# Attention over a masked graph: the projection of the values is moved behind the first units of macro 3

## The chip, the cores and the metric

The kernel runs on one core of a Trainium2 chip. The metric is the device time of one execution in microseconds (us). Five engines work side by side: TensorE (PE in the profile, its weight loads PEld), VectorE (DVE), ScalarE (ACT), GpSimd (POOL) and SyncE (SP, which here only issues transfers). They meet at semaphores.

## The reference

512 target rows attend to 512 neighbours with 8 heads of 16 values each, under an adjacency mask. The result is projected, added to x and normalised per row:

```
msg    = h_neigh[None] + E[edge_types]            # edge_types is adj, so E[1] where adj is 1
q      = (x   @ Wq.T + bq).reshape(512, 8, 16)
k      = (msg @ Wk.T + bk);  v = (msg @ Wv.T + bv)
scores = einsum('bhd,bnhd->bhn', q, k) / 4,  -1e9 where adj == 0
attn   = softmax(scores), 0 where adj == 0
out    = einsum('bhn,bnhd->bhd', attn, v) @ Wo.T + bo
return layernorm(x + out)
```

Where adj is 0 the weight is 0, so only msg with E[1] counts, and k and v are plain 512x128 matrices.

## The kernel before

**Tiling.** 128 target rows and 4 of the 8 heads make a *macro*; there are 8 (`MACROS`), macro m has rows `tile(m // 2)` and heads of half m % 2. Each head g of a macro lies in its own strip of 32 of the 128 partitions (`strip(g)`), so a matmul of one head uses 32 of TensorE's 128 rows, and those of different heads can run side by side. All of it is f32, which TensorE does in two instructions for each matmul.

**Stages of a macro.** (1) `units(m, heads)`, L547: scores with targets on the partitions, one matmul of 32x512 for each head, into a PSUM bank of `ps_u` (L534). (2) `unit_max`, L404, on VectorE: the masked row maximum, the *peak*, one instruction for each head (L420). (3) The peak becomes an extra row of q: by a small DMA for each head (L225), or for macros 0, 1 and 7 (`TURNED`) by `turn_peaks` on TensorE (L563) and `add_peaks` on VectorE (L432), which signals `shifted`. (4) `scores(m, heads)`, L594: scores again with neighbours on the partitions, less the peak, into `ps_s` (L607), 4 matmuls of 128 columns for each head. (5) `exp(m)` on ScalarE in the order of heads 2, 3, 0, 1 (L296). (6) The mask: by GpSimd (L262) for the heads in `POOL_HEADS` (3 and 1 for macro 0, 3 and 0 for macro 1), by VectorE (L439) for those in `DVE_HEADS`, and by TensorE ahead of the scores (`mask_scores`, L591) for the rest. (7) `values(m)`, L613: 16 matmuls with `v_ones` (values and a column of ones), all 128 rows, L627. (8) `copy_o` (L300, L459), then transposes, division, the output projection and the layernorm.

**Order on TensorE.** It is written out by hand from L680 on. After the projections of q and k and the units of macros 0 and 1 come the last projection of q (into `ps_s[0]`), the projection of v (L716 to L721, four matmuls of 128x128 over all rows, eight instructions, into `ps_s[1]`), `mask_scores(0)`, and then for p = 2 to 7: units(p, [0, 1]), scores(p-2, [2, 3]), units(p, [2, 3]), scores(p-2, [0, 1]), at p = 2 also `turn_peaks(1)`, from p = 3 on values(p-3), and mask_scores(p-1). At p = 3 `v_ready` is awaited ahead of values(0).

**Banks.** The four `ps_u` banks turn from macro to macro: `bank_of(m, g)`. `slot(m)` is the bank of head 0; `slot(2)` is `ps_u[1]`. It holds the units of head 0 of macro 2, after their maximum the turned peaks of macro 1, and then the unit of head 3 of macro 3. `unit_bank_free(3, 3)` waits for `shifted` to be 2.

**The values' path.** TensorE projects v (`v_proj`), ScalarE copies it to `v_sb` (`v_copied`, L332, ahead of `exp(0)`), GpSimd adds the bias into `v_ones` (`v_ready`, L253, ahead of its masks), TensorE uses it in values(0). `bank_free(0, 1)` (L584) waits for `v_copied`, since v lay in that bank. `mask_scores(0)` masks heads 2 and 0; for head 0 it waits for the third `q_act`, the copy at L329 of the last projection of q out of `ps_s[0]`.

**Order on ScalarE** around it: L329, L332, exp(0), mask_for_scores(1) (L288), mask_for_max(2) (L283), exp(1), copy_o(0), and so on. Engines other than TensorE do their instructions strictly as listed.

Of the kernel before, what the change touches and what calls it, by code (L numbers as in the profile page):

```python
# [10 lines left out]
ALU = mybir.AluOpType  # L11
ACT = mybir.ActivationFunctionType

P = 128
BT = BN = 512
D = 128
H = 8
DH = D // H
NT = BN // P
# [43 lines left out]
def attention_kernel(nc, kin, qin, vin, bv, adj, adj_t, out):  # L63
    with ExitStack() as ctx:
        def sb(name, shape, dt=F32):
            return ctx.enter_context(nc.sbuf_tensor(name, shape, dt))

        def psum(name, shape, dt=F32):
            return ctx.enter_context(nc.psum_tensor(name, shape, dt))

        def sem(name):
            return ctx.enter_context(nc.semaphore(name))

        ps_u = [psum(f"ps_u{g}", [P, BN]) for g in range(QUAD)]
        ps_s = [psum(f"ps_s{g}", [P, BN]) for g in range(QUAD)]
# [3 lines left out]
        vin_sb = sb("vin_sb", [P, 2 * D])  # L79
        bv_sb = sb("bv_sb", [P, D])  # L80
# [5 lines left out]
        msg = sb("msg", [P, BN])  # L86
# [6 lines left out]
        v_sb = sb("v_sb", [P, NT, D])  # L93
        v_ones = sb("v_ones", [P, NT, H, STRIP])
# [23 lines left out]
        vin_in, bv_in = sem("vin_in"), sem("bv_in")  # L118
# [6 lines left out]
        e_proj, k_proj, q_proj, v_proj = sem("e_proj"), sem("k_proj"), sem("q_proj"), sem("v_proj")  # L125
        k_act, k_dve, q_act, q_dve = sem("k_act"), sem("k_dve"), sem("q_act"), sem("q_dve")
        msg_ready, v_copied, v_ready, xb_ready = sem("msg_ready"), sem("v_copied"), sem("v_ready"), sem("xb_ready")
# [5 lines left out]
        peak_turned, shifted = sem("peak_turned"), sem("shifted")  # L133
# [20 lines left out]
        def q_bias(q):  # L154
            return qin_sb[:, QB + q:QB + q + 1]
# [7 lines left out]
        def tile(i):  # L163
            return slice(P * i, P * (i + 1))
# [9 lines left out]
        def slot(m):  # L174
            return bank_of(m, 0)
# [59 lines left out]
        @block.gpsimd  # L235
        def _(pool):
            nc.gpsimd.memset(ident32[:], 0.0).then_inc(zeroed, 1)
            nc.gpsimd.memset(ident[:], 0.0).then_inc(zeroed, 1)
            pool.wait_ge(zeroed, 2)
            for to in (ident32, ident):  # L240
                nc.gpsimd.affine_select(out=to[:], in_=to[:], compare_op=ALU.not_equal, fill=1.0,
                                        base=0, pattern=[[-1, P]], channel_multiplier=1).then_inc(consts_ready, 1)
            nc.gpsimd.memset(v_ones[:, :, :, DH:STRIP], 1.0).then_inc(ones_ready, 1)

            def mask_for_scores(i):
                nc.gpsimd.tensor_scalar(mask_t[:, :, tile(i)], adj_t_sb[:, :, tile(i)], 0.0, -BIG,  # L246
                                        ALU.is_equal, ALU.mult).then_inc(mask_t_ready[i], 1)

            pool.wait_ge(adj_t_in[0], 16)
            mask_for_scores(0)  # L250
            pool.wait_ge(bv_in, 16)
            pool.wait_ge(v_copied, 1)
            nc.gpsimd.tensor_tensor(v_ones[:, :, :, 0:DH], v_sb[:].rearrange("p t (h d) -> p t h d", h=H),  # L253
                                    bv_sb[:].rearrange("p (o h d) -> p o h d", o=1, h=H)
                                            .broadcast_to([P, NT, H, DH]),
                                    ALU.add).then_inc(v_ready, 1)

            def mask_probs(m, g):
                pool.wait_ge(adj_t_in[m // 4], 16)
                pool.wait_ge(exped, QUAD * m + HEADS.index(g) + 1)  # L260
                p = probs[:, m, g, :, :].bitcast(I32)
                nc.gpsimd.tensor_tensor(p, p, adj_t_sb[:, :, tile(m // 2)], ALU.mult).then_inc(pool_masked, 1)  # L262

            for m in range(MACROS):
                for g in POOL_HEADS[m]:
                    mask_probs(m, g)

        @block.scalar
        def _(act):
# [11 lines left out]
            def mask_for_max(i):  # L281
                act.wait_ge(adj_in[i], 16)
                nc.scalar.activation(mask_max[:, i, :], adj_sb[:, i, :], ACT.Copy, bias=-BIG,  # L283
                                     scale=BIG).then_inc(mask_ready, 1)
# [35 lines left out]
            for n, cols in enumerate(halves):  # L320
# [7 lines left out]
            act.wait_ge(q_proj, 4)  # L328
            nc.scalar.activation(q_sb[:, 1, P:BT], ps_s[0][:, 0:BT - P], ACT.Identity,  # L329
                                 bias=q_bias(1)).then_inc(q_act, 1)  # L330
            act.wait_ge(v_proj, 1)
            nc.scalar.activation(v_sb[:], ps_s[1][:].rearrange("p (t d) -> p t d", t=NT), ACT.Copy).then_inc(v_copied, 1)  # L332

            act.wait_ge(guard_ready, QUAD)
            for p in range(2, MACROS):
                exp(p - 2)
                if p >= 3:
                    copy_o(p - 3)
                if p == 2:
                    mask_for_scores(1)  # L340
                    mask_for_max(2)
                if p == 3:
                    nc.scalar.activation(xb[:], x_t, ACT.Identity, bias=qin_sb[:, QBO:QBO + 1]).then_inc(xb_ready, 1)
                if p == 4:
                    mask_for_scores(2)
                if p == 5:
                    mask_for_max(3)
                if p == 6:
                    mask_for_scores(3)
# [172 lines left out]
        def _(pe):  # L522
# [14 lines left out]
            def unit_bank_free(m, g):  # L537
                if m:
                    pe.wait_ge(unit_maxed[bank_user_ahead(m, g)], m)
                if m >= 2 and g == 3:  # L540

                    if m == 3:
                        pe.wait_ge(shifted, 2)
                    if m >= 4:
                        pe.wait_ge(o_copied[m - 4], 1)

            def units(m, heads):  # L547
                for g in heads:
                    unit_bank_free(m, g)
                    unit(m, g, slice(0, BN)).then_inc(unit_scored[g], 1)  # L550
# [19 lines left out]
            def bank_free(m, g):  # L570
                if m == LASTM:
                    if g == 2:
                        exp_done(m - 1, 2)
                    else:
                        for u in range(QUAD):
                            pe.wait_ge(unit_maxed[u], MACROS)
                        if g == 1:
                            pe.wait_ge(o_copied[4], 1)
                elif m and g in DVE_HEADS[m - 1]:
                    pe.wait_ge(dve_masked, done_by(DVE_HEADS, m - 1))  # L580
                elif m:
                    exp_done(m - 1, g)
                else:
                    pe.wait_ge([q_act, v_copied, q_act, q_act][g], [3, 1, 1, 2][g])  # L584

            def mask_scores(m):
                for g in HEADS:
# [6 lines left out]
            def scores(m, heads):  # L594
                q = m % 2
                if m in TURNED:
                    pe.wait_ge(shifted, TURNED.index(m) + 1)
                    shifted_q = qs[:, TURNED.index(m), :]
                else:
                    pe.wait_ge(peak_in[m], 16 * QUAD)  # L600
                    shifted_q = q_sb[:, q, tile(m // 2)]
                for g in heads:
                    if not by_pe(m, g):
                        bank_free(m, g)
                for t in range(NT):
                    for g in heads:
                        last = nc.tensor.matmul(score_bank(m, g)[:, tile(t)], k_sb[strip(g), q, tile(t)],  # L607
                                                shifted_q[strip(g), :], start=not by_pe(m, g), stop=True,
                                                skip_group_check=True)
                        if t == NT - 1:  # L610
                            last.then_inc(scored[g], 1)
# [101 lines left out]
                    turn_peaks(0)  # L713
            pe.wait_ge(shifted, 1)
            project_q(1, ps_s[0][:, 0:BT - P], slice(P, BT))
            pe.wait_ge(vin_in, 16)  # L716
            pe.wait_ge(msg_ready, 1)
            pe.wait_ge(k_act, 3)
            for t in range(NT):
                last = nc.tensor.matmul(ps_s[1][:, tile(t)], msg[:, tile(t)], vin_sb[:, 0:D], start=True, stop=True)  # L720
            last.then_inc(v_proj, 1)  # L721
            mask_scores(0)
            for p in range(2, MACROS):
                units(p, [0, 1])
                scores(p - 2, [2, 3])
                units(p, [2, 3])
                scores(p - 2, [0, 1])
                if p == 2:
                    turn_peaks(1)
                if p == 3:  # L730
                    pe.wait_ge(v_ready, 1)
                    pe.wait_ge(ones_ready, 1)
                if p == LASTM:
                    turn_o(0)
                if p >= 3:
                    values(p - 3)
                mask_scores(p - 1)
# [51 lines left out]
```

## Time and profile before

| | |
|---|---|
| median of 2 runs | 51.02 us (50.75 and 51.3) |
| the profiled execution | 50.08 us |
| its span, first to last instruction | 48.3 us |
| busy: PE, PEld | 43.0, 32.1 us |
| busy: DVE, ACT, POOL | 33.4, 31.6, 24.8 us |
| granted clock of TensorE | 1.0 in the mean over the span |

The profile is of one execution. The span is shorter than its time by 1.8 us of start and end. Busy time of TensorE counts from the start of a matmul to its modelled end, and matmuls of different heads overlap, so a busy TensorE can have rows that stand idle.

### The profile page before, as it was taken

What the parts mean: (1) busy time and instruction counts of PE and PEld (TensorE: products, weight loads), DVE (VectorE), ACT (ScalarE), POOL (GpSimd) and SP (SyncE); (2) the same over time, 40 slices, a digit from 0 to 9 for tenths busy, and PEclk for the clock granted to TensorE, in tenths of its full rate; (3) what the DMA queues carried; (4) which work ended last, traced back from release to release, by engine and by line L of the source; (5) the groups of instructions that cost most, each with busy time, mean ns of one, the idle gap of its engine ahead of it and who ended that gap; (6) DMA issues with size and microseconds to landing.
All of it is one profiled execution on the core that took longest, in us unless ns stands there. A gap on an engine that the chain in (4) does not pass through costs nothing.

```text
span 48.3 us, 1779 instructions
## 1 busy us (share of the span) xinstructions
PE 43.0 (89%) x685; PEld 32.1 (66%) x685; DVE 33.4 (69%) x116; ACT 31.6 (65%) x64; POOL 24.8 (51%) x27
## 2 busy tenths in 40 slices
PE   3989599999999999999999999999999999989000
PEld 1319577565787598698698697897848868846000
DVE  3405649979408998969989959999722893683930
ACT  0009917650637989969959949969359999484400
POOL 4800000870055794996947938939999991000000
PEclk9999999999999999999999999999999999999999
DMA  0499998797000011010010120110000000002111
GB/s 0 68 361 288 263 384 284 265 383 259 0 14 0 0 8 1 1 1 14 0 1 0 1 21 0 1 1 0 14 0 0 14 0 0 0 0 73 36 54 54
DMA packets 6231, 3.46 MB, mean 72 GB/s; under 512 B 3152, under 2 KB 5840, under 8 KB 6224
## 3 DMA queue, kind: packets, MB, share of 16 engines
q1 hardware_dynamic: 5360, 2.50, 19.4%
q10 hardware_dynamic: 864, 0.85, 5.4%
q8 instruction: 5, 0.08, 0.7%
q14 instruction: 2, 0.02, 0.1%
HBM read 3.08 MB, written 0.26 MB: 69 GB/s over the span
## 4 chain that ended last, share of the span: by engine, by line
PE 79%; DVE 6%; DMA 6%; ACT 2%; issue 1%
PE ps_s L607 22%; PE ps_u L534 16%; PE ps_u L627 11%; DMA qin_sb<-qin 6%; PE ps_s L531 5%; PE ps_s L627 4%; PE ps_s L591 4%; PE ps_s L528 4%; PE ps_s L720 2%; DVE y_sb L483 2%; DVE stats L471 2%; PE ps_u L563 2%; PE ps_u L653 1%; PE ps_u L658 1%; PE ps_u L641 1%
## 5 line engine op out<-in xcount | busy, mean ns | idle before, releaser
L420 DVE CUSTOM_DVE_ANT_0 masked<-ps_u,mask_max 128x512 bf16<-128x512 f32 x32 | 20.4, 687 | 4.5 <-issue 2.0
L262 POOL TENSOR_TENSOR probs<-probs,adj_t_sb 128x512 int32<-128x512 int32 x16 | 20.0, 1280 | 4.9 <-ACT probs L296 4.9
L534 PE MATMUL ps_u<-k_sb,q_sb 32*128 32x512 f32 (+1 forms) x80 | 16.2, 528 | 0.5 <-ACT k_sb L311 0.5
L296 ACT ACTIVATE probs<-ps_s 128x512 f32<-128x512 f32 x23 | 12.2, 598 | 4.0 <-PE ps_s L607 3.9
L607 PE MATMUL ps_s<-q_sb,k_sb 32*128 32x128 f32 x160 | 9.9, 281 | 0.0
L607 PEld LDWEIGHTS ps_s<-q_sb,k_sb 32*128 32x128 f32 x160 | 8.7, 186 | 0.2 <-issue 0.2
L534 PEld LDWEIGHTS ps_u<-k_sb,q_sb 32*128 32x128 f32 x80 | 6.1, 184 | 3.1 <-issue 2.6
L627 PE MATMUL ps_u<-probs,v_ones 128*32 128x128 f32 x160 | 5.4, 276 | 0.0
L246 POOL TENSOR_SCALAR mask_t<-adj_t_sb 128x512 bf16<-128x512 int32 x1 | 1.9, 1932 | 6.3 <-DMA adj_t_sb<-adj_t 6.3
L607 PE MATMUL ps_s<-qs,k_sb 32*128 32x128 f32 x72 | 5.2, 279 | 0.0
L607 PEld LDWEIGHTS ps_s<-qs,k_sb 32*128 32x128 f32 x72 | 4.6, 186 | 0.4 <-DVE qs L432 0.4
L439 DVE SCALAR_TENSOR_TENSOR probs<-mask_t,ps_s 128x512 f32<-128x512 bf16 x6 | 4.0, 685 | 1.0 <-ACT ps_s L296 0.9
L627 PEld LDWEIGHTS ps_u<-probs,v_ones 128*32 128x32 f32 x160 | 4.1, 109 | 0.7 <-issue 0.2
L278 ACT ACT_TABLE_LOAD x1 | 1.3, 1283 | 3.6 <-issue 3.6
L296 ACT ACTIVATE ps_s<-ps_s 128x512 f32<-128x512 f32 x6 | 3.5, 604 | 0.0
L525 PE MATMUL ps_u<-const-bfloat16-1.0 128*128 128x512 bf16 x6 | 2.7, 623 | 0.8 <-PEq L782 0.8
L627 PE MATMUL ps_s<-probs,v_ones 128*32 128x128 f32 x96 | 3.2, 275 | 0.0
L253 POOL TENSOR_TENSOR v_ones<-v_sb,bv_sb 128x512 f32<-128x512 f32 x1 | 1.3, 1263 | 3.3 <-ACT v_sb L332 3.3
L627 PEld LDWEIGHTS ps_s<-probs,v_ones 128*32 128x32 f32 x96 | 2.5, 109 | 0.4 <-ACT probs L296 0.2
L591 PE MATMUL ps_s<-mask_t,ident 128*128 128x512 bf16 x7 | 2.5, 386 | 0.0
L300 ACT ACTIVATE o_sb<-ps_u,guard 128x128 f32<-128x128 f32 x5 | 1.8, 369 | 0.6 <-PE ps_u L627 0.6
L283 ACT ACTIVATE mask_max<-adj_sb 128x512 bf16<-128x512 int32 x3 | 1.9, 633 | 0.4 <-DMA adj_sb<-adj 0.4
(89 smaller groups left out, 53.8 us busy)
## 6 DMA issues: line engine op xcount, KB each, us to landing
adj_t_sb<-adj_t SPq DMA_DIRECT2D x2, 512.0 KB, 7.4
adj_sb<-adj SPq DMA_DIRECT2D x3, 256.0 KB, 7.3
q_sb<-peak SPq DMA_DIRECT2D x20, 0.5 KB, 2.0
kin_sb<-kin ACTq DMA_DIRECT2D x1, 194.0 KB, 3.1
qin_sb<-qin ACTq DMA_DIRECT2D x1, 192.0 KB, 5.3
qin_sb<-qin SPq DMA_DIRECT2D x1, 129.5 KB, 2.9
kin_sb<-kin ACTq DMA_DIRECT2D x1, 128.0 KB, 3.3
kin_sb<-kin SPq DMA_DIRECT2D x1, 128.0 KB, 3.1
```

Of the source, the lines that this page charges most:

```text
L246: nc.gpsimd.tensor_scalar(mask_t[:, :, tile(i)], adj_t_sb[:, :, tile(i)], 0.0, -BIG, ALU.is_equal, ALU.mult).then_inc(mask_t_ready[i], 1)
L262: nc.gpsimd.tensor_tensor(p, p, adj_t_sb[:, :, tile(m // 2)], ALU.mult).then_inc(pool_masked, 1)
L296: nc.scalar.activation(to, s, ACT.Exp, scale=SCALE).then_inc(exped, 1)
L420: nc.vector.tensor_tensor_reduce(masked[:, g, :], bank_of(m, g)[:], mask_max[:, m // 2, :], 1.0, FLOOR, ALU.add, ALU.max, to).then_inc(uni ...
L439: nc.vector.scalar_tensor_tensor(probs[:, m, g, :, :], mask_t[:, :, tile(m // 2)], BIG, s, ALU.add, ALU.min).then_inc(dve_masked, 1)
L525: nc.tensor.matmul(ps_u[0][:], ones[:, 0:P], ones, start=True, stop=True)
L528: nc.tensor.matmul(to, w_k[q], rhs, start=True, stop=True).then_inc(k_proj, 1)
L531: nc.tensor.matmul(to, w_q[q], x_t[:, cols], start=True, stop=True).then_inc(q_proj, 1)
L534: return nc.tensor.matmul(bank_of(m, g)[:, cols], q_sb[strip(g), m % 2, tile(m // 2)], k_sb[strip(g), m % 2, cols], start=True, stop=True)
L591: nc.tensor.matmul(score_bank(m, g)[:], ident[:], mask_t[:, :, tile(m // 2)], start=True, stop=False, skip_group_check=True)
L607: last = nc.tensor.matmul(score_bank(m, g)[:, tile(t)], k_sb[strip(g), q, tile(t)], shifted_q[strip(g), :], start=not by_pe(m, g), stop=Tr ...
L627: last = nc.tensor.matmul(sum_of(m)[strip(g), :], v_ones[:, t, QUAD * q + g, :], probs[:, m, g, t, :], start=(t == 0), stop=(t == NT - 1))
```

## The change

- TensorE: the four matmuls that project v go from ahead of `mask_scores(0)` to p = 3, behind units(3, [0, 1]) and ahead of scores(1, [2, 3]). They write `slot(2)`, so they wait for `shifted` to be 2. The unit of head 3 of macro 3 uses that bank next and waits for `v_copied`.
- ScalarE: the copy of v goes from ahead of exp(0) to behind mask_for_max(2), ahead of exp(1).
- GpSimd: the bias of v is added behind the two masks of macro 0, no longer ahead of them.
- Head 1 of the scores of macro 0 waits for the third `k_act` (that copy reads `ps_s[1]`) in place of `v_copied`.

```diff
@@ gpsimd
             mask_for_scores(0)
-            pool.wait_ge(bv_in, 16)
-            pool.wait_ge(v_copied, 1)
-            nc.gpsimd.tensor_tensor(v_ones[:, :, :, 0:DH], v_sb[:].rearrange("p t (h d) -> p t h d", h=H),
-                                    ...
-                                    ALU.add).then_inc(v_ready, 1)
@@
             for m in range(MACROS):
                 for g in POOL_HEADS[m]:
                     mask_probs(m, g)
+                if m == 0:
+                    pool.wait_ge(bv_in, 16)
+                    pool.wait_ge(v_copied, 1)
+                    nc.gpsimd.tensor_tensor(v_ones[:, :, :, 0:DH], ...
+                                            ALU.add).then_inc(v_ready, 1)
@@ scalar
-            act.wait_ge(v_proj, 1)
-            nc.scalar.activation(v_sb[:], ps_s[1][:].rearrange("p (t d) -> p t d", t=NT), ACT.Copy).then_inc(v_copied, 1)
@@
                 if p == 2:
                     mask_for_scores(1)
                     mask_for_max(2)
+                    act.wait_ge(v_proj, 1)
+                    nc.scalar.activation(v_sb[:], slot(2)[:].rearrange("p (t d) -> p t d", t=NT),
+                                         ACT.Copy).then_inc(v_copied, 1)
@@ tensor, unit_bank_free
                     if m == 3:
-                        pe.wait_ge(shifted, 2)
+                        pe.wait_ge(v_copied, 1)
@@
+            def project_v():
+                pe.wait_ge(vin_in, 16)
+                pe.wait_ge(msg_ready, 1)
+                pe.wait_ge(shifted, 2)
+                for t in range(NT):
+                    last = nc.tensor.matmul(slot(2)[:, tile(t)], msg[:, tile(t)], vin_sb[:, 0:D], start=True, stop=True)
+                last.then_inc(v_proj, 1)
@@ tensor, bank_free
-                    pe.wait_ge([q_act, v_copied, q_act, q_act][g], [3, 1, 1, 2][g])
+                    pe.wait_ge([q_act, k_act, q_act, q_act][g], [3, 3, 1, 2][g])
@@ tensor, the order
             project_q(1, ps_s[0][:, 0:BT - P], slice(P, BT))
-            pe.wait_ge(vin_in, 16)
-            pe.wait_ge(msg_ready, 1)
-            pe.wait_ge(k_act, 3)
-            for t in range(NT):
-                last = nc.tensor.matmul(ps_s[1][:, tile(t)], msg[:, tile(t)], vin_sb[:, 0:D], start=True, stop=True)
-            last.then_inc(v_proj, 1)
             mask_scores(0)
             for p in range(2, MACROS):
                 units(p, [0, 1])
+                if p == 3:
+                    project_v()
                 scores(p - 2, [2, 3])
```

## Rows read from the trace of the kernel before

**Rows 1.** The page: busy time, and the chain that ended last.

```profile
PE 43.0 (89%) x685; PEld 32.1 (66%) x685; DVE 33.4 (69%) x116; ACT 31.6 (65%) x64; POOL 24.8 (51%) x27
...
PE 79%; DVE 6%; DMA 6%; ACT 2%; issue 1%
```

**Rows 2.** Busy time by stretch (windows); x counts instructions; PEclk is the granted clock.

```profile
16.20:18.80 2.60, 2.60 (x42) 2.29 (x41) 2.46 (x9) 2.48 (x6) 2.34 (x2) 1.00 0.13 4
...
20.10:22.20 2.10, 2.10 (x41) 1.95 (x40) 1.61 (x6) 1.69 (x5) 1.67 (x2) 1.00 0.07 1
...
23.50:26.90 3.40, 3.40 (x74) 3.00 (x73) 3.22 (x10) 2.85 (x7) 2.51 (x3) 1.00 0.09 1
```

**Rows 3.** Timeline, PE, 11 to 14 us: start, duration, instructions [idle before <-releaser].

```profile
11.25 0.91 PE L531 MATMUL ps_s<-qin_sb,kin_sb 128*128 128x384 f32 x2
12.00 1.05 PE L720 MATMUL ps_s<-vin_sb,msg 128*128 128x128 f32 x8
12.89 0.59 PE L591 MATMUL ps_s<-mask_t,ident 128*128 128x512 bf16 x2
...
13.10 0.38 PE L591 MATMUL ps_s<-mask_t,ident 128*128 128x512 bf16 x1
13.41 0.70 PE L534 MATMUL ps_u<-k_sb,q_sb 32*128 32x512 f32 x2
...
13.95 0.59 PE L534 MATMUL ps_u<-k_sb,q_sb 32*128 32x512 f32 x2
```

**Rows 4.** Timeline, ACT, POOL and DVE, 12 to 15 us.

```profile
12.20 0.58 ACT L329 ACTIVATE q_sb<-ps_s,qin_sb 128x384 f32<-128x384 f32 x1 [1.70 <-PE ps_s L531]
...
13.09 0.60 ACT L332 ACTIVATE v_sb<-ps_s 128x512 f32<-128x512 f32 x1 [0.31 <-PE ps_s L720]
...
13.84 1.26 POOL L253 TENSOR_TENSOR v_ones<-v_sb,bv_sb 128x512 f32<-128x512 f32 x1 [3.31 <-ACT v_sb L332]
...
14.67 0.69 DVE L420 CUSTOM_DVE_ANT_0 masked<-ps_u,mask_max 128x512 bf16<-128x512 f32 x1 [2.01 <-issue]
```

**Rows 5.** Timeline, PE and PEld, 16 to 20 us.

```profile
16.19 1.15 PE L534 MATMUL ps_u<-k_sb,q_sb 32*128 32x512 f32 x3
...
16.64 0.29 PEld L534 LDWEIGHTS ps_u<-k_sb,q_sb 32*128 32x128 f32 x2 [0.16 <-DVE peak L420]
...
16.84 0.60 PE L607 MATMUL ps_s<-qs,k_sb 32*128 32x128 f32 x6
17.18 0.59 PE L534 MATMUL ps_u<-k_sb,q_sb 32*128 32x512 f32 x1
...
17.84 0.60 PE L534 MATMUL ps_u<-k_sb,q_sb 32*128 32x512 f32 x2
17.86 0.64 PE L607 MATMUL ps_s<-qs,k_sb 32*128 32x128 f32 x8
18.27 0.59 PE L534 MATMUL ps_u<-k_sb,q_sb 32*128 32x512 f32 x2
...
18.80 1.08 PE L627 MATMUL ps_u<-probs,v_ones 128*32 128x128 f32 x32
19.81 0.39 PE L591 MATMUL ps_s<-mask_t,ident 128*128 128x512 bf16 x1
```

**Rows 6.** Timeline, POOL, ACT and DVE, 16 to 20 us.

```profile
16.04 2.50 POOL L262 TENSOR_TENSOR probs<-probs,adj_t_sb 128x512 int32<-128x512 int32 x2 [0.94 <-ACT probs L296]
16.50 0.28 DVE L432 TENSOR_TENSOR qs<-ps_u,q_sb 128x128 f32<-128x128 f32 x1
17.26 0.65 ACT L283 ACTIVATE mask_max<-adj_sb 128x512 bf16<-128x512 int32 x1
18.04 1.65 ACT L296 ACTIVATE probs<-ps_s 128x512 f32<-128x512 f32 x3
...
19.26 2.51 POOL L262 TENSOR_TENSOR probs<-probs,adj_t_sb 128x512 int32<-128x512 int32 x2 [0.72 <-ACT probs L296]
```

More of the change, by code:

```diff
@@ L250, in _ @@
             mask_for_scores(0)
-            pool.wait_ge(bv_in, 16)
-            pool.wait_ge(v_copied, 1)
-            nc.gpsimd.tensor_tensor(v_ones[:, :, :, 0:DH], v_sb[:].rearrange("p t (h d) -> p t h d", h=H),
-                                    bv_sb[:].rearrange("p (o h d) -> p o h d", o=1, h=H)
-                                            .broadcast_to([P, NT, H, DH]),
-                                    ALU.add).then_inc(v_ready, 1)
             def mask_probs(m, g):
@@ L266, in _ @@
                     mask_probs(m, g)
+                if m == 0:
+                    pool.wait_ge(bv_in, 16)
+                    pool.wait_ge(v_copied, 1)
+                    nc.gpsimd.tensor_tensor(v_ones[:, :, :, 0:DH], v_sb[:].rearrange("p t (h d) -> p t h d", h=H),
+                                            bv_sb[:].rearrange("p (o h d) -> p o h d", o=1, h=H)
+                                                    .broadcast_to([P, NT, H, DH]),
+                                            ALU.add).then_inc(v_ready, 1)
         @block.scalar
```

## The prediction

> **What bounds the kernel now.** I read the page first [rows 1]: TensorE is busy for 43.0 of 48.3 us and 79% of the chain that ended last is TensorE's, so what counts is when TensorE gets to its next piece, and another engine counts only where TensorE waits for it. The windows by stage [rows 2] show the steady state: a macro costs 3.4 us of TensorE, of which 2.1 us are units and scores (41 matmuls) and the rest values and mask. The same units and scores took 2.6 us at p = 3, from 16.2 to 18.8 us, the stage into which the change puts the projection. That stage has slack, then, and the question is whether the projection can use it. The timeline answers it.
>
> In the timeline of TensorE the reader is to see that heads run side by side. At 13.41 two units start together, and their second instructions come together at 13.95 [rows 3]; the scores of the two other heads run in the same microsecond. I read the array as four lanes of 32 rows, each with its own order. A matmul over all 128 rows, such as the projection, needs all four free.
>
> **Part 1, the front.** Eight instructions of L720 leave, from 12.00 to 12.89, 0.89 us [rows 3]. That doesn't move the next work by 0.89 us. mask_scores(0) has two masks, at 12.89 and 13.10, and the second waits for the copy L329, which starts at 12.20, released by the projection of q, and ends at 12.78 [rows 4]. Neither of those moves. What passes from an ACT end to a TensorE start: the exponentials of 18.04 end at 19.69, the mask that waited for them starts at 19.81 [rows 5, 6], 0.12 us; I take 0.14. So the second mask starts at 12.92 instead of 13.10: **0.18 us gained**, and 0.7 us of the removed time is now a wait for ScalarE. The new waits of bank_free(0, 1) and the later place of L332 cost nothing here: k_act 3 is long past, and exp(0) starts when its scores do. Bounds: 0 (no gain) and 0.89 (the copy is not what holds it). Nearest is 0.18, since both ends of that gap are rows.
>
> From there to the second unit of macro 3 everything is a chain between TensorE and VectorE (VectorE stood idle for 2.01 us until the first unit of macro 2 was there at 14.67 [rows 4]), and all of it comes 0.18 us earlier.
>
> **Part 2, the projection at p = 3.** Before, unit 0 starts at 16.19, unit 1 at 16.64, released by a maximum of VectorE, and its second instruction at 17.18; scores(1, [2, 3]) start at 16.84, beside unit 1, as soon as add_peaks has ended at 16.78 [rows 5, 6]. So the slack of 0.5 us lies in lanes 2 and 3 ahead of 16.84, while lanes 0 and 1 fill one after the other. The projection can't use it: it waits for the same shifted = 2, and behind that for lane 1. From a second instruction of 512 columns to the start of a full-row matmul it is 0.53 us (18.27 to 18.80 [rows 5]). So it starts at 17.18 - 0.18 + 0.53 = 17.53. It keeps the array for 0.89 us, and a strip matmul behind a full-row one starts about 0.1 us later still (13.10 to 13.41 is 0.31 for a mask whose neighbour follows it at 0.21 [rows 3]). Scores(1, [2, 3]) start at 18.5, not at 16.84.
>
> Then they run alone. Before, from them to units(3, [2, 3]) it was 1.00 us (16.84 to 17.84), from there to values(0) 0.96 us (17.84 to 18.80 [rows 5]). Lanes 2 and 3 need both in a row again, so they are done at 18.5 + 1.00 + 0.96 = 20.46. TensorE alone would thus bring values(0) at **20.46 instead of 18.80**.
>
> **Part 3, the values' path.** v_proj comes 1.05 us after the start [rows 3], at 18.58. L332 started 0.04 us after that signal and took 0.60 [rows 4]: v_copied at 19.22. ScalarE is free for it (L283 ends at 17.91, less 0.18 [rows 6]), and behind it in the queue stands only exp(1), whose first scores end at about 19.5. Unit 3 of macro 3 waits for v_copied, and with it the scores of heads 0 and 1 queued behind it; they go at 19.3, need 0.96 us and are still done by 20.3, ahead of lanes 2 and 3, so that new wait costs nothing. GpSimd has done its two masks at 18.54 - 0.18 = 18.36 [rows 6], then waits for v_copied, starts 0.15 us after it and takes 1.26 us [rows 4]: 19.37 to 20.63. With 0.12 us to TensorE values(0) start at **20.75**. That is the later of the two paths, by 0.3 us: before, v_ready had 3.7 us to spare (15.10 against 18.80), now it gates.
>
> Behind it: GpSimd takes the masks of macro 1 from 20.75 instead of 19.26 and needs 2.51 us [rows 6], until 23.3, while values(1) come 3.4 us after values(0), at 24.1. The transfers of peaks on SP move with the maxima and are wanted two stages later. The mask at 19.81 waited for an exponential, about 0.1 us behind the last matmul of values(0); exp(1) is now ahead of that, so 0.1 us comes back.
>
> **The sum**: 20.75 - 18.80 - 0.1 = **+1.85 us**. Behind p = 3 the stages are full (3.40 busy of 3.40 [rows 2]), nothing there hangs on an absolute time, so nothing is given back. Against the profiled execution: 50.08 + 1.85 = 51.9. That execution lies 0.9 us under the median of the two runs shown, 51.02; the mean of all three is 50.7, and with it I get 52.55; I say 52.5.
>
> The Trainium skill ("TensorE: Matmul & The Clock Gate", "Part 3: Packing small matmuls") says that matmuls start and end strictly in the order of the program, also where they sit in different row groups. In this trace scores of head 0 and 1 and units of other strips interleave, and three unit instructions begin within 16.19 to 16.84, so lanes look independent. By the page's rule unit 1 would start behind the second instruction of unit 0, and the projection and the sum would come at most 0.1 us later: +1.95.
>
> **The rivals.**
>
> *A, the projection overlaps.* If the eight matmuls slip in beside unit 1 from 16.6 on, the 0.5 us of slack is used. For it speaks that stage p = 3 took 2.6 us against 2.1 [rows 2]; against it, that full-row work never starts beside a strip of 512 columns in these rows. But even then the values' path holds: L283 ends at 17.73, the copy at 18.33, GpSimd (masks until 18.36) adds until 19.77, values(0) at 19.9: +1.1, less 0.1 gives +1.0, 51.1 in the profile's terms, 51.7 in mine. This straddles the 2% line.
>
> *B, not slower: the front gives everything.* If the second mask is held by TensorE's own work and not by L329, the start of macro 2 comes 0.89 us earlier, and the exponentials and GpSimd's masks with it. With the overlap of A on top, GpSimd is done with the masks at 17.65 and with the bias at 19.05, and values(0) start at 19.2: +0.4, less 0.1 gives +0.3, 51.0 in my terms. Its place is the gap between L531 and the second L591; it decides if that mask starts before 12.6. Against it stands L329's end at 12.78 and its semaphore, which is in the code. Even here the order on GpSimd, two masks and then the bias, keeps it from being faster.
>
> *C, slower than forecast.* The gate at values(0) leaves VectorE and GpSimd in another phase: maxima of macro 3's last units, at 20.5, and the masks of macro 1 bunch behind values(0). If one more stage slips by one VectorE maximum (0.69 us [rows 4]), it is +2.5: 53.2. Against it: VectorE has 0.2 us and GpSimd 0.9 us free in a stage of 3.4 [rows 2].
>
> **How the numbers follow.** Forecast 0.62; A 0.14; B 0.06; C 0.13; something unseen 0.05. Two per cent is what a measurement of this kernel can tell from no change, here 1.0 us. The forecast and C are slower by more; A is so half the time: slower 0.81. Same: half of A, B, some of the rest: 0.15. Faster 0.04. The range goes from A's 51.7 less the uncertainty of the base (50.08 to 50.71 for one and the same kernel), 51.3, to C's with some more base, 53.4. B is left out.
>
> **What would show it.** In the profile of the changed kernel: the second L591 of macro 0 near 12.9, with TensorE waiting about 0.7 us ahead of it for ACT L329; the projection from about 17.5, its first matmul behind unit 1 and no score beside it; scores(1, [2, 3]) from 18.5; L253 from 19.4, now a releaser of L627; values(0) at 20.75; from there each stage as long as before. If the projection starts ahead of 17.2 lanes are shared and A holds; if macro 2's units start at 12.5, B. The prediction is wrong if values(0) come before 20 us, or if a later stage is shorter than before by half a microsecond, so that the lag is given back.

## The result and the profile after

The changed kernel takes 52.62 us in the median of 11 runs (51.99 to 54.31), the kernel before 50.84 us in 10 runs of the same session (50.08 to 52.49). The ratio is 1.038, 95% interval 1.030 to 1.046: slower, by about 1.9 us. In a second session (k0 below) it was 52.22 against 50.52 us, ratio 1.037 (1.031 to 1.043). The medians are over all runs, while the ratios leave out the executions in a second, slower state, so the two don't divide out exactly.

The first profile of the changed kernel, of a 54.16 us execution, has a disturbed start, so the reading is done on k0. Timeline of TensorE, the kernel before and then that first profile, the same four matmuls:

```profile
4.09 1.03 PE L528 MATMUL ps_s<-kin_sb 128*128 128x257 f32 x4
```

```profile
4.12 1.92 PE L530 MATMUL ps_s<-kin_sb 128*128 128x257 f32 x4
```

The same work takes nearly twice as long in the second, as at 1.2 in place of 2.4 GHz. The granted clock fits that as far as it is on record: its record begins, at the full 1.00, at 3.93 us before, at 3.48 in k0 and only at 9.90 in the first profile (ahead of it the windows print 1.00 for want of a record). How long this start lasts differs from profile to profile here. From the last projection of q on (the 384-column L531 of [rows 3], L533 after) the profiles agree to 0.02 us wherever the programs do, except where a load lands late (k4 below). So I compare kernels by **the distance** from the start of that projection to the end of the last VectorE instruction, and give positions as if that projection had started at 11.25. Timeline, last instruction of VectorE, before and k0:

```profile
45.92 0.41 DVE L483 TENSOR_SCALAR y_sb<-ps_s,mean_var,rstd 128x128 f32<-128x128 f32 x1
```

```profile
47.81 0.41 DVE L485 TENSOR_SCALAR y_sb<-ps_s,mean_var,rstd 128x128 f32<-128x128 f32 x1
```

That is 46.33 - 11.25 = 35.08 us before and 48.22 - 11.24 = 36.98 us after, +1.90. The page of k0 answers to [rows 1]: PE is busy for 44.4 us in place of 43.0 with the same 685 instructions, since fewer of them overlap, and no other engine's time changes by more than 0.1 us. What was added is time in which strips of TensorE stand idle.

```profile
PE 44.4 (89%) x685; PEld 32.0 (64%) x685; DVE 33.3 (66%) x116; ACT 31.7 (63%) x64; POOL 24.8 (49%) x27
```

Timeline of TensorE in k0, the front, which answers to [rows 3]:

```profile
11.24 0.91 PE L533 MATMUL ps_s<-qin_sb,kin_sb 128*128 128x384 f32 x2
12.00 0.38 PE L602 MATMUL ps_s<-mask_t,ident 128*128 128x512 bf16 x1
12.83 0.39 PE L602 MATMUL ps_s<-mask_t,ident 128*128 128x512 bf16 x1 [0.46 <-ACT q_sb L330]
13.15 0.70 PE L536 MATMUL ps_u<-k_sb,q_sb 32*128 32x512 f32 x2
```

The first mask moves by the whole 0.89 us, the second only from 13.10 to 12.83, and its bracket names the copy of q. The stage p = 3, which answers to [rows 5]:

```profile
15.93 1.57 PE L536 MATMUL ps_u<-k_sb,q_sb 32*128 32x512 f32 x4
17.43 1.16 PE L555 MATMUL ps_u<-vin_sb,msg 128*128 128x128 f32 x8
18.52 1.35 PE L618 MATMUL ps_s<-qs,k_sb 32*128 32x128 f32 x18
19.52 0.60 PE L536 MATMUL ps_u<-k_sb,q_sb 32*128 32x512 f32 x2
...
20.68 1.08 PE L638 MATMUL ps_u<-probs,v_ones 128*32 128x128 f32 x32
21.70 0.39 PE L602 MATMUL ps_s<-mask_t,ident 128*128 128x512 bf16 x1
```

Units alone, then the projection alone, then scores alone; only from 19.52 do four strips work together. ScalarE and GpSimd in k0, which answer to [rows 4, 6]:

```profile
18.63 0.60 ACT L342 ACTIVATE v_sb<-ps_u 128x512 f32<-128x512 f32 x1 [0.98 <-PE ps_u L555]
...
15.79 2.49 POOL L256 TENSOR_TENSOR probs<-probs,adj_t_sb 128x512 int32<-128x512 int32 x2 [4.06 <-ACT probs L297]
19.37 1.26 POOL L264 TENSOR_TENSOR v_ones<-v_sb,bv_sb 128x512 f32<-128x512 f32 x1 [1.08 <-ACT v_sb L342]
```

The bias ends at 20.63 and values(0) start at 20.68. In the waits of k0 L264 now has a row as a releaser of TensorE, which it had not before:

```profile
PEld ps_u L638 <- POOL v_ones L264: 0.2, 1, 0.2
```

### The profile page after: what moved, and what is told of

Its sections match the earlier page's. It is cut to its first block, busy times and chain, and to the rows that moved or that the text cites. A ratio compares the mean times of both kernels' runs of the same rounds, so it can differ in the third digit from the quotient of the medians.

```text
span 52.4 us, 1779 instructions
## 1 busy us (share of the span) xinstructions
PE 47.2 (90%) x685; PEld 34.2 (65%) x685; DVE 33.3 (64%) x116; ACT 31.7 (60%) x64; POOL 24.7 (47%) x27
## 4 chain that ended last, share of the span: by engine, by line
PE 81%; DVE 6%; DMA 5%; ACT 2%; issue 1%
PE ps_s L618 21%; PE ps_u L536 18%; PE ps_u L638 10%; PE ps_s L530 6%; PE ps_s L533 6%; DMA qin_sb<-qin 5%; PE ps_s L638 4%; PE ps_s L602 4%; PE ps_u L555 2%; DVE y_sb L485 2%; DVE stats L473 2%; PE ps_u L574 1%; PE ps_u L664 1%; PE ps_u L669 1%; ACT q_sb L330 1%
## 5 line engine op out<-in xcount | busy, mean ns | idle before, releaser
L536 PE MATMUL ps_u<-k_sb,q_sb 32*128 32x512 f32 (+1 forms) x80 | 17.1, 582 | 0.0
L530 PE MATMUL ps_s<-kin_sb 128*128 128x256 f32 (+1 forms) x8 | 3.5, 586 | 0.0
L530 PEld LDWEIGHTS ps_s<-kin_sb 128*128 128x128 f32 x8 | 2.4, 332 | 0.4
```

The lines of the kernel that those rows point to most:

```text
L530: nc.tensor.matmul(to, w_k[q], rhs, start=True, stop=True).then_inc(k_proj, 1)
L536: return nc.tensor.matmul(bank_of(m, g)[:, cols], q_sb[strip(g), m % 2, tile(m // 2)], k_sb[strip(g), m % 2, cols], start=True, stop=True)
```

## The experiments

The theory under test is the prediction's. *The front*: the copy of q holds back most of what is freed. *The array*: a full-row projection between units and scores parts work that ran side by side. *The values' path*: copy and bias, behind the masks, are the later of two ways to values(0). The main rival: one of these alone makes the loss. The table gives the distance as defined above.

| kernel | values(0) at | distance, us | against before | ratio of times (95%) |
|---|---|---|---|---|
| before | 18.80 | 35.08 | | |
| k0, the change | 20.69 | 36.98 | +1.90 | 1.037 (1.031 to 1.043) |
| k1, order on GpSimd alone | 19.84 | 36.12 | +1.04 | |
| k2, change without bias | 20.59 | 36.88 | +1.80 | 1.043 (1.038 to 1.047) |
| k3, ahead of the units | 19.91 | 36.27 | +1.19 | 1.024 (1.019 to 1.028) |
| k4, other bank for q | 20.15 | 36.44 | +1.36 | 1.028 (1.022 to 1.033) |
| k5, k3 and k4 | 19.28 | 35.58 | +0.50 | 1.012 (1.007 to 1.017) |
| k9, k5 with early waits | 19.21 | 35.50 | +0.42 | 1.012 (1.007 to 1.017) |
| k6, no projection | 18.74 | 35.03 | -0.05 | 1.011 (1.004 to 1.018) |
| k8, nor its waits | 18.54 | 34.98 | -0.10 | 0.998 (0.994 to 1.002) |
| k7, bias ahead of masks | 23.25 | 40.92 | +5.84 | 1.114 (1.105 to 1.124) |

**k0, the changed kernel again.**

> The changed kernel once more, for a profile in which TensorE reaches its full clock as early as in the profile of before (there the two instructions of the first projection of q take 0.6 us and the first units 1.15 us). All theories: 1.9 us above the kernel before; values(0) near 20.7 us from the start of the span, where before they stood at 18.80.

52.22 us, values(0) at 20.68, as shown.

**k1, only the order on GpSimd**, on the kernel before.

```diff
             mask_for_scores(0)
-            (bias of the values, v_ready)
             for m in range(MACROS):
                 for g in POOL_HEADS[m]:
                     mask_probs(m, g)
+                if m == 0: (bias of the values, v_ready)
```

> The kernel before, with only the order on GpSimd changed: the two masks of macro 0 first, then the bias of the values. Theory (two paths to values(0), the later one counts): the masks end at 18.54 as before, the bias at 19.8, values(0) start at 19.9 in place of 18.80; 1.0 us slower than before. Rival (all of the loss is made on TensorE, the order on GpSimd is free): no change.

Four runs spread from 51.73 to 53.47 us, too far for a ratio; the trace decides. Timeline of TensorE in k1 (its projection of q starts at 11.91, 0.66 later than before):

```profile
20.50 1.08 PE L628 MATMUL ps_u<-probs,v_ones 128*32 128x128 f32 x32 [0.97 <-POOL v_ones L264]
```

20.50 - 0.66 = 19.84, 0.97 us of it an open wait for the bias, and +1.04 at the end. This small part of the change is no free reordering: in the old place of the projection it alone costs 1.04 us. In k0 it hides under the delay of TensorE.

**k2, the change without the bias.** ScalarE writes `v_ones` itself; bv is left out.

```diff
-  activation(v_sb[:], slot(2)..., ACT.Copy).then_inc(v_copied, 1)      # ScalarE
+  activation(v_ones[:, :, :, 0:DH], slot(2)..., ACT.Copy).then_inc(v_copied, 1)
-  tensor_tensor(v_ones..., v_sb..., bv_sb..., ALU.add)                  # GpSimd
-  pe.wait_ge(v_ready, 1)
+  pe.wait_ge(v_copied, 1)
```

> The changed kernel with ScalarE writing the projected values straight into v_ones; the addition of bv on GpSimd is left out. Theory (TensorE alone brings values(0) at 20.4, the values' path at 20.7): only 0.25 us faster than the changed kernel, 1.6 us slower than before. Rival (the values' path makes the loss, as the bias stands behind the masks): 1.0 us or more faster than the changed kernel.

Timeline of TensorE in k2 (0.66 later than before at the projection of q):

```profile
21.25 1.08 PE L633 MATMUL ps_u<-probs,v_ones 128*32 128x128 f32 x32
```

Values(0) at 20.59: taking 1.26 us off the values' path gains 0.10 us. So TensorE by itself is 1.79 us late and the values' path adds 0.10; my 0.25 was too much. By the times k2 is, if anything, slower than k0; its distance says 0.10 less. The times hold the start too, where the projection of q began at 11.91 in the profile of k2 and at 11.24 in that of k0, and tenths can't be read from them.

**k3, the projection ahead of the units.**

```diff
             for p in range(2, MACROS):
-                units(p, [0, 1])
                 if p == 3:
                     project_v()
+                units(p, [0, 1])
```

> The changed kernel with the same projection ahead of units(3, [0, 1]) in place of behind them. Theory (the projection parts units and scores that would run side by side; drain and lonely strips cost as much as the projection itself): projection from 16.6, all four strips together from 17.6, TensorE ready for values(0) at 19.5, the values' path at 19.8; 0.9 us faster than the changed kernel, 1.0 slower than before. Rival (the loss is the array time of the eight instructions and the gate of the values, wherever they stand): within 0.2 us of the changed kernel.

Timeline of TensorE in k3 (0.30 later than before at the projection of q):

```profile
16.98 1.13 PE L555 MATMUL ps_u<-vin_sb,msg 128*128 128x128 f32 x8 [0.68 <-DVE qs L434]
18.04 0.70 PE L536 MATMUL ps_u<-k_sb,q_sb 32*128 32x512 f32 x2
18.05 0.71 PE L618 MATMUL ps_s<-qs,k_sb 32*128 32x128 f32 x8
...
20.21 1.08 PE L638 MATMUL ps_u<-probs,v_ones 128*32 128x128 f32 x32
```

Units and scores start together again, at 17.74, and values(0) come at 19.91: 0.71 us better than k0 at the end, though two units now wait too and TensorE stands for 0.68 us ahead of the projection. The rival, array time alone, said at most 0.2. The forecast was 0.9: values(0) are 0.1 us later than said, since the projection starts 0.15 us after the peaks are added, not 0.07, and each step of the values' path follows from it. Of the 0.78 us by which they come earlier than in k0, another 0.07 is lost behind them.

**k4, another bank for the last projection of q.**

```diff
-            pe.wait_ge(shifted, 1)
-            project_q(1, ps_s[0][:, 0:BT - P], slice(P, BT))
+            pe.wait_ge(k_act, 3); pe.wait_ge(q_act, 2)
+            project_q(1, ps_s[1][:, 0:BT - P], slice(P, BT))
-                    pe.wait_ge([q_act, k_act, q_act, q_act][g], [3, 3, 1, 2][g])
+                    pe.wait_ge([shifted, q_act, q_act, q_act][g], [1, 3, 1, 2][g])
```

> The changed kernel, with the last projection of q written to ps_s[1] in place of ps_s[0], so that the second mask of macro 0 no longer waits for ScalarE's copy of it (head 1 of the scores does, later). Times here are from the start of that projection of q at 11.24 us, as in the profile of the changed kernel. Theory (the copy of q holds back 0.62 us of the 0.89 us that the moved projection frees): second mask at 12.22 in place of 12.83, all of macro 2 and values(0) 0.62 us earlier, at 20.07; 1.3 us slower than before. Rival (VectorE or another engine holds macro 2 as well): less than 0.2 us comes of it.

+1.36 against 1.3 expected. The masks come at 12.09 and 12.30 here, 0.09 us late: in this execution the adjacency landed late, and GpSimd's mask_t, which they also need, ended only just ahead of them. Timeline of k4 (0.28 later than before):

```profile
10.30 1.93 POOL L246 TENSOR_SCALAR mask_t<-adj_t_sb 128x512 bf16<-128x512 int32 x1 [7.99 <-DMA adj_t_sb<-adj_t]
...
12.37 0.59 PE L602 MATMUL ps_s<-mask_t,ident 128*128 128x512 bf16 x2
```

In k5, with the same front, they come at 12.00 and 12.21.

**k5, k3 and k4 together.**

> Both: the projection ahead of units(3, [0, 1]) and the last projection of q in ps_s[1]. Theory (the two prices add up, 0.7 and 0.62): values(0) at 19.3, 0.55 us slower than before. Rival (the masks of macro 0 on GpSimd, then the bias, become the gate): values(0) not before 19.6.

+0.50, forecast 0.55: the two prices add up. The bias ends at 19.22, values(0) start at 19.28, so the values' path still gates. What it hangs on is no longer the order on GpSimd. Timeline of GpSimd in k5 (0.21 later than before):

```profile
15.37 2.49 POOL L256 TENSOR_TENSOR probs<-probs,adj_t_sb 128x512 int32<-128x512 int32 x2 [4.82 <-ACT probs L297]
18.16 1.27 POOL L264 TENSOR_TENSOR v_ones<-v_sb,bv_sb 128x512 f32<-128x512 f32 x1 [0.30 <-ACT v_sb L342]
```

The masks end at 17.65, and the bias waits for the copy of v, which ends at 17.81. With the front open in full, the late place of the projection is what is left: it starts at 16.05, behind the peaks, and the scores at 17.12, against 16.84 before.

**k6, no projection.** The projection and the bias are left out; msg stands in for v. ScalarE's copy waits for `shifted` to be 2 in place of `v_proj`, and values(0) wait for `v_copied`. Cut short:

```diff
     def project_v():
         (the three waits)
-        for t in range(NT): last = nc.tensor.matmul(slot(2)..., msg..., vin_sb...)
-        last.then_inc(v_proj, 1)
-    activation(v_sb[:], slot(2)..., ACT.Copy)        # and the bias on GpSimd
+    activation(v_ones[:, :, :, 0:DH], msg..., ACT.Copy)
-                        pe.wait_ge(v_copied, 1)      # unit 3 of macro 3
+                        pe.wait_ge(shifted, 2)
```

> The changed kernel without the four matmuls that project v and without the bias: ScalarE copies msg into v_ones in their place, and the last unit of macro 3 waits for the peaks again. Theory (all that the change costs hangs on these matmuls and the path behind them, and all it gains is at the front): values(0) at 18.54, the end 0.26 us ahead of the kernel before. Rival (the front gives the whole 0.89 us): the end 0.89 us ahead.

Theory and rival were both wrong: values(0) at 18.74, not 18.54, and the end 0.05 us ahead (its ratio, 1.011, holds the start of the executions too). Timelines of k6, TensorE and VectorE (no shift):

```profile
16.79 0.38 PE L610 MATMUL ps_s<-qs,k_sb 32*128 32x128 f32 x2
16.92 0.59 PE L531 MATMUL ps_u<-k_sb,q_sb 32*128 32x512 f32 x1
...
16.25 0.29 DVE L429 TENSOR_TENSOR qs<-ps_u,q_sb 128x128 f32<-128x128 f32 x1
```

The peaks are added at 16.54 and the scores start at 16.79, 0.25 us later, where before it was 0.06 (16.78 and 16.84 in [rows 5, 6]). The difference between the programs there are three waits, two of them met long ago.

**k8, nor the waits.** As k6, the waits for vin and msg ahead of `mask_scores(0)`, `project_v` gone.

> As k6_no_projection (no projection of v, no bias), and the three waits of the projection leave their place between the units and the scores too; those for the loaded weights and for msg stand ahead of mask_scores(0), as in the kernel before. In k6 the scores of macro 1 began 0.26 us after the peaks were added, where before it was 0.06. Theory (waits one after the other cost TensorE 0.2 us there, though all but one are long met): scores(1) at 16.58, values(0) at 18.54, the end 0.26 us ahead of the kernel before. Rival (ScalarE's copy of msg ahead of exp(1) gives the 0.2 us back): as k6, 0.05 us ahead.

TensorE did as the theory says, the end did not. Timelines of k8, TensorE and ScalarE (no shift):

```profile
16.58 0.60 PE L605 MATMUL ps_s<-qs,k_sb 32*128 32x128 f32 x6
...
18.53 1.08 PE L625 MATMUL ps_u<-probs,v_ones 128*32 128x128 f32 x32
19.68 0.39 PE L589 MATMUL ps_s<-mask_t,ident 128*128 128x512 bf16 x1
...
17.00 0.65 ACT L279 ACTIVATE mask_max<-adj_sb 128x512 bf16<-128x512 int32 x1
17.52 0.65 ACT L337 ACTIVATE v_ones<-msg 128x512 f32<-128x512 f32 x1
18.04 1.59 ACT L292 ACTIVATE probs<-ps_s 128x512 f32<-128x512 f32 x3
```

Scores at 16.58 and values(0) at 18.54, 0.26 us early. But ScalarE, with two masks and the copy in a row, starts exp(1) at 18.04, as before, its third exponential ends at 19.63, and the mask that waits for it starts at 19.68 against 19.81. Half of the 0.26 us is gone there and the end is 0.10 us ahead, 0.998 of the time, which is no difference. So with a projection that costs nothing at all, and the copy in its new place on ScalarE, the new order would have been worth 0.1 us.

**k9, k5 with the two waits early.**

> k5_both with the waits for vin and msg ahead of mask_scores(0). Theory: the projection starts 0.1 us sooner behind the peaks, at 15.95, and with it the values' path, which gates; values(0) at 19.2, the end 0.1 us earlier than k5, 0.4 us slower than before. Rival (the early waits hide nothing): as k5.

Values(0) at 19.21 against 19.28, +0.42 against +0.50: the projection starts at 15.95 in place of 16.05, as forecast, and the gain goes through. It is too small for the ratios.

**k7, the change with the bias ahead of the masks**, as GpSimd had it before.

> The changed kernel with the bias ahead of GpSimd's masks of macro 0, as in the kernel before. Theory: GpSimd stands idle for v_copied until 19.37, bias to 20.63, masks to 23.1, values(0) at 23.2: 4.4 us slower than before. Rival (the masks have slack): as the changed kernel.

Values(0) at 23.25, as forecast, but the whole is 5.84 us slower, not 4.4. Windows of k7 (the stretch, then busy time and count of each engine, granted clock, DMA share, GB/s):

```profile
11.00:23.20 12.20, 9.13 (x105) 6.10 (x101) 7.66 (x24) 6.41 (x12) 3.82 (x4) 1.00 0.12 27
23.20:24.40 1.20, 1.15 (x33) 0.87 (x33) 0.00 (x0) 0.00 (x0) 1.20 (x2) 0.86 0.01 0
24.40:28.10 3.70, 3.70 (x44) 3.15 (x41) 0.98 (x3) 1.87 (x4) 1.31 (x2) 0.58 0.02 4
28.10:40.00 11.90, 11.90 (x259) 9.94 (x255) 10.96 (x34) 9.86 (x21) 9.02 (x8) 1.00 0.09 4
```

Behind the idle stretch ahead of values(0) the granted clock falls to 1.2 GHz for much of the next macro (0.58 in the mean of 3.7 us), and values(1) follow values(0) by 4.86 us where it is 3.34 in k0. That is 1.5 us more, of which 0.1 comes back later; with the 4.4 us it makes the 5.8.

## Why the prediction was right

All positions from the start of the span, with the projection of q at 11.25:

| step | forecast | measured | in |
|---|---|---|---|
| second mask, before 13.10 | 12.92 | 12.83 | k0 |
| projection starts | 17.53 | 17.44 | k0 |
| scores(1, [2, 3]), before 16.84 | 18.5 | 18.52 | k0 |
| units(3, [2, 3]), before 17.84 | 19.50 | 19.52 | k0 |
| v_copied | 19.22 | 19.23 | k0 |
| TensorE ready for values(0), before 18.80 | 20.46 | 20.59 | k2 |
| bias ends | 20.63 | 20.63 | k0 |
| values(0) | 20.75 | 20.69 | k0 |
| given back behind it | 0.1 | 0 | k0 |
| sum | +1.85 | +1.90 | k0 |

The path of the prediction is the measured one, with one step missed, the wait of unit 3 that was put at nothing, and four more terms off in size. At values(0) the errors nearly cancel, so that +1.85 lies closer to +1.90 than its terms do to theirs; that much is luck. The time was forecast at 52.5 us and measured at 52.62.

- *The front*, 0.18 forecast, 0.27 measured: 0.05 us pass from the end of the copy (12.78) to the mask (12.83), not the 0.14 that I took, which came from a wait that ended elsewhere. That it was the copy is shown by k4 and k5, where the mask no longer waits and the front moves by 0.80 and 0.89 us.
- *The length of the projection*, 0.97 us forecast from its start to the scores, 1.08 measured (17.44 to 18.52). It takes 1.16 us in k0 where it took 1.05 in [rows 3]: its second instruction starts 0.21 us behind the first, and before it was 0.11. This cancels the 0.09 us that the front gave beyond the forecast, and only so did the scores and v_copied come as forecast.
- *TensorE's own path*, 1.66 forecast, 1.79 measured. I had the scores of heads 0 and 1 start at 19.3 behind the wait for v_copied and be done by 20.3, "so that new wait costs nothing". In k0 and k2 their first starts at 19.50, 0.27 us behind the copy, and they, not the units, end last. The same 0.27 us stand between the copy and these scores in k3 (18.45 to 18.72) and in k5 (17.81 to 18.08). From the scores of heads 2 and 3 to a TensorE that is ready it is 2.07 us in k2, where it was 1.96 before and 1.95 in k6, whose unit 3 waits for the peaks again. So unit 3's wait costs 0.1 us, hidden in k0 under the bias; no run changes this wait alone.
- *The lead of the values' path*, 0.3 forecast, 0.10 measured (k2), for this reason and because GpSimd hands over in 0.05 us, not 0.12.
- *The 0.1 us given back* behind values(0) did not come. From values(0) to the next mask it is 1.01 us in [rows 5] and 1.02 in k0 (20.68 to 21.70). The wait at 19.81 had ended just as the matmuls of values(0) did, and hid nothing.

The base that I chose, 50.7, lies between the two medians of before, 50.84 and 50.52.

Rival A, the overlap, falls: L555 starts behind unit 1 and nothing stands beside it. Rival B falls with the second mask at 12.83. Its remark, that even with an open front and an overlap the order on GpSimd keeps the kernel from being faster, stays untested: no kernel here has the overlap, and in k5, with the front open in full, the bias waits for the copy of v and not for the masks. Rival C falls: values(1) follow values(0) by 3.34 us in k0, against 3.40 before, and no stage slips.

The page "TensorE: Matmul & The Clock Gate" of the Trainium skill ("Part 3: Packing small matmuls") has matmuls start and end strictly in program order. The rows of k6 speak against the end, as the profile models it: the first scores start at 16.79 and take 0.38 us, to 17.17, while the second instruction of unit 1, ahead of them in the program, starts at 16.92 and ends at 17.51. The trace of the kernel before speaks against the start too: scores of heads 0 and 1 start at 17.68, ahead of the units of heads 2 and 3 at 17.84, which stand before them in the program. The sum by that rule, +1.95, is no further from the measured +1.90 than my own +1.85, so the time does not tell the two apart; the rows do.

No kernel here beats the one before. k8 bounds what this move, with the copy where it is, could give at 0.1 us, and the best full version, k9, is 0.4 us behind.

## What to carry to other kernels

A stretch in which TensorE is not full is of use only to work that can run in the idle strips: a matmul over all rows between matmuls of single strips waits for the last of them and holds up all of the next, and here its 0.89 us of array time became 2.05 (values(0) at 20.59 in k2, at 18.54 in k8). Ask of every piece of work that is moved later what stood behind it before (here copy and bias, 3.7 us of slack) and of the place that it leaves what the next instruction waits for besides (here a copy, so that 0.27 of 0.89 us came free). Reordering a queue of an engine that is half idle looks free and is not, if one of the two pieces is late: k1 cost 1.04 us.

## What the runs showed of the hardware

- Waits in TensorE's queue that were long met still cost it time where they stood just ahead of the next work, behind a stall: 0.2 us for the three of the projection, two of them long met (k6 against k8), 0.1 us for these two (k5 against k9). Each is read from one profile of each kernel.
- In k7 the granted clock fell from 1.00 to 0.50 at 24.1 us, behind a wait of TensorE of 2.59 us and 0.8 us after it had resumed work, and was back at 27.5 us; that cost another 1.5 us behind values(0). Waits of 0.46 us (k0), 0.68 us (k3) and 0.97 us (k1) left it at 1.00. In k0 it fell only at 47.86 us, when TensorE had no work left.
- The two profiles of the changed kernel differ almost only ahead of the last projection of q (it starts at 13.44 us in one and at 11.24 in the other, the records of the full clock at 9.90 and 3.48); behind it they agree to 0.02 us over 37 us.
